# A decoder's first attention: the order of a round on TensorE, deeper by one round, and half of the values moved into rounds 2 and 3

### What is the reference?

```python
def _L0_attn_ref(query, Wq, Wk, Wv, Wp, bp):
    q = jnp.einsum('bnd,hde->bhne', query, Wq) * scale
    k = jnp.einsum('bmd,hde->bhme', query, Wk)
    v = jnp.einsum('bmd,hde->bhme', query, Wv)
    logits = jnp.einsum('bhne,bhme->bhnm', q, k)
    attn = jax.nn.softmax(logits, axis=-1)
    out = jnp.einsum('bhnm,bhme->bnhe', attn, v)
    ...
    return jnp.dot(out, Wp) + bp
...
x = x + _L0_attn_ref(_layernorm(x, axis=-1), L0_attn_Wq, L0_attn_Wk, L0_attn_Wv, L0_attn_Wp, L0_attn_bp)
x = x + _L0_xattn_ref(ctx_768, _layernorm(x, axis=-1), mask_BxS2_bk0, ...)
```

### What was edited?

In a round p from 3 on, TensorE now runs turn_probs(p - 2), project(p + 1), project_out(p - 5), scores(p), weigh(p - 3). The third and fourth values products run after project(3) and in round 3, both through bank 7, and weigh(0) waits for their copies. Context values and the first turn now come after the second pair's scores. ScalarE and VectorE take their work in a matching order; among it ScalarE makes the exponentials of heads 2 and 3 before it copies the context's output values (`VO`), and VectorE's copy of the fourth values product stands behind low(4).

```diff
@@ -494,9 +494,10 @@
                 mt, half = u // 2, u % 2
                 if u == 1:
                     pe.wait_ge(S["a_gl"], 2)
-                if u >= 2:
-
-                    pe.wait_ge(S[("a_vc_act", "a_vc_dve")[u % 2]], 1)
+                if u == 2:
+                    pe.wait_ge(S["x_voc"], HX)
+                if u == 3:
+                    pe.wait_ge(S["a_vc_act"], 2)
                 mm(pb(bank), XF[:, mt * P:(mt + 1) * P], WV[:, half * 512:(half + 1) * 512]).then_inc(S["a_v"], 1)
 
             def scores(p):
@@ -522,7 +523,7 @@
                     if p >= 1:
                         pe.wait_ge(S[("a_ptc_dve", "a_ptc_act")[j]], p)
                     else:
-                        pe.wait_ge(S[("a_vc_act", "a_vc_dve")[j]], 2)
+                        pe.wait_ge(S[("a_vc_act", "a_vc_dve")[j]], 1)
                     for mt in range(NT):
                         for i in range(NT):
                             last = turn(pb(3 + j, mt * N + i * P, mt * N + (i + 1) * P),
@@ -535,6 +536,8 @@
                 pe.wait_ge(S["a_ptc_act"], p + 1)
                 if p == 0:
                     pe.wait_ge(S["x_klc"], 1)
+                    pe.wait_ge(S["a_vc_act"], 2)
+                    pe.wait_ge(S["a_vc_dve"], 2)
                 if p >= 1:
                     pe.wait_ge(S["a_on"], p)
                 for mt in range(NT):
@@ -612,21 +615,28 @@
             pe.wait_ge(S["a_wv_in"], 16)
             values(0, 3)
             values(1, 4)
-            values(2, 3)
-            values(3, 4)
             project(2)
+            scores(1)
             context_values()
-            scores(1)
+            turn_probs(0)
             context_keys_turn()
-            turn_probs(0)
-            for p in range(2, PAIRS):
+            project(3)
+            values(2, 7)
+            scores(2)
+            for p in range(3, PAIRS):
+                turn_probs(p - 2)
                 if p < PAIRS - 1:
                     project(p + 1)
+                if p == 3:
+                    values(3, 7)
+                if p >= 5:
+                    project_out(p - 5)
                 scores(p)
-                turn_probs(p - 1)
-                weigh(p - 2)
-                if p >= 3:
-                    project_out(p - 3)
+                weigh(p - 3)
+            turn_probs(PAIRS - 2)
+            project_out(PAIRS - 5)
+            weigh(PAIRS - 3)
+            project_out(PAIRS - 4)
             turn_probs(PAIRS - 1)
             weigh(PAIRS - 2)
             project_out(PAIRS - 3)
@@ -1021,34 +1031,39 @@
 
             def copy_values(u):
                 act.wait_ge(S["a_v"], u + 1)
-                A(VA[:, u * 512:(u + 1) * 512], pb(3), ACT.Copy).then_inc(S["a_vc_act"], 1)
+                A(VA[:, u * 512:(u + 1) * 512], pb(3 if u == 0 else 7), ACT.Copy).then_inc(S["a_vc_act"], 1)
 
             act.wait_ge(S["x_k"], 1)
             A(SQC[:, :], pb(5), ACT.Square).then_inc(S["x_sq"], 1)
             act.wait_ge(S["x_vt"], 1)
             A(VTX[:, :], pb(7), ACT.Copy).then_inc(S["x_vtc"], 1)
-            for p in range(PAIRS):
-                if 2 <= p < PAIRS - 1:
+            copy_values(0)
+            exps(1)
+            high(2)
+            exps(2)
+            exps(3)
+            act.wait_ge(S["x_vo"], 1)
+            for hd in (1, 0):
+                A(VO[:, 6 * hd * D:(6 * hd + MT) * D], pb((7, 5)[hd]), ACT.Copy).then_inc(S["x_voc"], 1)
+            copy_probs(0)
+            act.wait_ge(S["x_knT"], 1)
+            A(KXH[:, 0:M], pb(5), ACT.Copy, scale=col("xw", "gcol", 6, 7)).then_inc(S["x_khc"], 1)
+            high(3)
+            copy_values(2)
+            exps(4)
+            exps(5)
+            for p in range(3, PAIRS):
+                copy_probs(p - 2)
+                if p < PAIRS - 1:
                     high(p + 1)
-                if p == 0:
-                    copy_values(0)
-                else:
-                    exps(2 * p)
-                if p == 1:
-                    act.wait_ge(S["x_knT"], 1)
-                    A(KXH[:, 0:M], pb(5), ACT.Copy, scale=col("xw", "gcol", 6, 7)).then_inc(S["x_khc"], 1)
+                exps(2 * p)
+                if p == PAIRS - 1:
+                    copy_out(p - 3)
                 exps(2 * p + 1)
-                if p == 0:
-                    copy_values(2)
-                    high(2)
-
-                    act.wait_ge(S["x_vo"], 1)
-                    for hd in (1, 0):
-                        A(VO[:, 6 * hd * D:(6 * hd + MT) * D], pb((7, 5)[hd]), ACT.Copy).then_inc(S["x_voc"], 1)
-                if p >= 1:
-                    copy_probs(p - 1)
-                if p >= 2:
-                    copy_out(p - 2)
+                if p < PAIRS - 1:
+                    copy_out(p - 3)
+            copy_probs(PAIRS - 2)
+            copy_out(PAIRS - 3)
             copy_probs(PAIRS - 1)
             copy_out(PAIRS - 2)
             copy_out(PAIRS - 1)
@@ -1310,42 +1325,42 @@
 
             def copy_values(u):
                 dve.wait_ge(S["a_v"], u + 1)
-                V.tensor_copy(VA[:, u * 512:(u + 1) * 512], pb(4)).then_inc(S["a_vc_dve"], 1)
+                V.tensor_copy(VA[:, u * 512:(u + 1) * 512], pb(4 if u == 1 else 7)).then_inc(S["a_vc_dve"], 1)
 
             for p in range(PAIRS):
+                if p >= 2:
+                    copy_probs(p - 2)
+                if p >= 1:
+                    invert_sums(2 * p - 1)
                 if 1 <= p < PAIRS - 1:
                     low(p + 1)
+                if p == 3:
+                    copy_values(3)
                 maximum(2 * p)
+                maximum(2 * p + 1)
                 if p == 0:
-                    maximum(1)
                     low(1)
                     dve.wait_ge(S["x_sq"], 1)
                     o.did(V.reduce_sum(SS[:, 0:8], SQC[:, :].rearrange("p (n e) -> p n e", e=EX), AX.X))
                     o.wait()
                     V.tensor_scalar(SS[:, 0:8], SS[:, 0:8], 1.0 / EX, 1e-16, ALU.mult, ALU.max).then_inc(S["x_ss"], 1)
                     copy_values(1)
-                    invert_sums(0)
+                invert_sums(2 * p)
+                if p == 0:
                     dve.wait_ge(S["x_rr"], 1)
                     V.tensor_tensor(KN[:, 0:M].rearrange("p (n e) -> p n e", e=EX), pb(5).rearrange("p (n e) -> p n e", e=EX),
                                     RR[:, 0:8].rearrange("p (n o) -> p n o", o=1).broadcast_to([P, 8, EX]),
                                     ALU.mult).then_inc(S["x_kn"], 1)
-                if p == 0:
-                    copy_values(3)
-                else:
-                    maximum(2 * p + 1)
-                if p >= 1:
-                    copy_probs(p - 1)
-                if p >= 1:
-                    invert_sums(2 * p)
-                if p == 1:
+                if p == 2:
                     dve.wait_ge(S["x_khc"], 1)
                     V.scalar_tensor_tensor(out=KXL[:, 0:M], in0=pb(5), scalar=col("xw", "gcol", 6, 7),
                                            in1=KXH[:, 0:M].bitcast(f32), op0=ALU.mult,
                                            op1=ALU.subtract).then_inc(S["x_klc"], 1)
-                invert_sums(2 * p + 1)
                 if p == 4:
                     dve.wait_ge(S["a_wqk2_in"], 32)
                     V.tensor_scalar(mkb[:, :], mk8[:, :], -1.0, 1e30, ALU.add, ALU.mult).then_inc(S["b_mk"], 1)
+            copy_probs(PAIRS - 2)
+            invert_sums(2 * PAIRS - 1)
             copy_probs(PAIRS - 1)
             dve.wait_ge(S["a_y"], 1)
             for i in range(NT):
```

### Where does the old version spend its time?

One profiled execution on the slowest core, in us unless ns is written; L12 is line 12 of the kernel. 1 busy time (PEld: TensorE's weight loads), 2 busy tenths in 40 slices (PEclk: granted clock), 3 DMA queues, 4 the chain that ended last, 5 costly groups with the idle time before them and its releaser, 6 DMA issues.

```text
span 182.3 us, 3353 instructions; the slowest of 8 cores (178.6 to 182.3 us)
## 1 busy us (share of the span) xinstructions
PE 168.1 (92%) x1190; PEld 123.0 (67%) x1195; DVE 108.4 (59%) x306; ACT 103.0 (56%) x249; POOL 77.5 (43%) x145
## 2 busy tenths in 40 slices
PE   7679999999999789998999989899999999999992
PEld 2365776677656446977999756546766656599992
DVE  2606566666833375477975755499897221576675
ACT  2427496666661646456975645745775863383330
POOL 2302737666680428982940111399940000133340
PEclk9978999999999999999999999999999999999999
DMA  5799989400000000000000150000000000000000
GB/s 117 190 406 323 339 275 348 153 23 4 0 0 4 0 0 0 4 0 0 0 4 4 29 216 4 0 0 0 0 4 0 0 4 0 0 0 5 0 0 29
DMA packets 2995, 11.31 MB, mean 62 GB/s; under 512 B 322, under 2 KB 1475, under 8 KB 2212
## 3 DMA queue, kind: packets, MB, share of 16 engines
q1 hardware_dynamic: 2980, 11.11, 18.5%
HBM read 10.98 MB, written 0.13 MB: 61 GB/s over the span
## 4 chain that ended last, share of the span: by engine, by line
PE 66%; DVE 14%; ACT 6%; POOL 5%; DMA 4%; issue 2%; SPq 1%; DVEq 0%
PE PP L235 60%; DVE e_max L1649 4%; DMA a_wqk<-in_wqk 4%; POOL a_probs L404 3%; PE PP L528 2%; DVE a_negmax L1295 2%; PE PP L678 2%; ACT a_probs L1000 2%; PE PP L472 1%; ACT e_probsT L1212 1%; POOL rstd L366 1%; DVE pack_start L1467 1%; DVE a_probsT L1302 1%; ACT a_qk_high L993 1%; POOL b_inv_norms L366 1%
## 5 line engine op out<-in xcount | busy, mean ns | idle before, releaser
L366 POOL TENSOR_TENSOR rstd<-bn_mean_var,minus_half 128x2 f32<-128x2 f32 (+1 forms) x6 | 4.5, 756 | 43.5 <-DVE bn_mean_var L1242 42.7
L235 PE MATMUL PP<-ones_for_clock 128*128 128x512 bf16 x74 | 20.5, 407 | 1.7 <-POOL ones_for_clock L389 1.3
L1212 ACT ACTIVATE e_probsT<-PP 128x512 f32<-128x512 f32 x32 | 17.7, 600 | 6.6 <-PE PP L235 6.0
L1000 ACT ACTIVATE a_probs<-PP,a_negmax 128x256 f32<-128x256 f32 x32 | 14.8, 473 | 8.8 <-DVE a_negmax L1295 8.8
L1649 DVE TENSOR_REDUCE e_max<-PP 128x2 f32<-128x1024 f32 x16 | 18.9, 1220 | 1.4 <-PE PP L235 1.3
L404 POOL TENSOR_SCALAR a_probs<-a_probs,a_recip 128x256 f32<-128x256 f32 x32 | 15.0, 487 | 11.0 <-DVE a_recip L1307 11.0
L1467 DVE SCALAR_TENSOR_TENSOR pack_start<-PP,router,pack_start 128x128 f32<-128x128 f32 x50 | 14.3, 344 | 4.9 <-PE PP L235 4.7
L235 PEld LDWEIGHTS PP<-ones_for_clock 128*128 128x128 bf16 x79 | 7.5, 103 | 10.7 <-issue 4.3
L1295 DVE TENSOR_REDUCE a_negmax<-PP 128x2 f32<-128x512 f32 x16 | 10.3, 683 | 5.8 <-PE PP L235 5.8
L235 PE MATMUL PP<-e_q_with_max,e_k_stacked 128*128 128x256 f32 x64 | 12.8, 305 | 0.0
L457 POOL TENSOR_TENSOR hidden<-silu,up 128x256 f32<-128x256 f32 x9 | 6.7, 740 | 14.3 <-ACT silu L1130 14.3
(11 more groups left out here) (268 smaller groups left out, 446.8 us busy)
## 6 DMA issues: line engine op xcount, KB each, us to landing
c_w<-in_w SPq DMA_DIRECT2D x2, 1024.0 KB, 13.5
pack_fw<-in_fw SPq DMA_DIRECT2D x1, 1104.0 KB, 26.7
f_gate<-in_fg SPq DMA_DIRECT2D x1, 1088.0 KB, 15.6
f_up<-in_fu SPq DMA_DIRECT2D x1, 1088.0 KB, 5.1
pack_cw<-in_cw SPq DMA_DIRECT2D x1, 1028.0 KB, 18.5
pack_ew<-in_ew SPq DMA_DIRECT2D x1, 838.0 KB
a_wqk<-in_wqk SPq DMA_DIRECT2D x1, 768.0 KB
pack_aw<-in_aw SPq DMA_DIRECT2D x1, 768.0 KB, 11.0
```

The source lines that it names most:

```text
L235: return mm_(o, l, r, start=first, stop=last)
L366: nc.gpsimd.tensor_tensor(dst, src, halves[:, 0:src.shape[1]], ALU.pow).then_inc(done, 1)
L1000: last = A(PA[h % 4][:, i * N:(i + 1) * N], pb(h % 3, i * N, (i + 1) * N), ACT.Exp, bias=NMXA[:, 2 * h + i:2 * h + i + 1], accum_out=SUMA[ ...
L1212: A(PTE[k][:, 2 * j * N:(2 * j + 2) * N], pb(turned_bank(u)), ACT.Exp, scale=1.0 / math.sqrt(EY)).then_inc(S["e_exp"], 1)
```

### How fast was the old version?

| What | Value |
|---|---|
| time, median of 3 runs | 182.9 us (182.28 to 183.67) |
| the profiled execution's own time | 184.28 us |
| its span, slowest core (core 0) | 182.3 us |
| spans of the other cores | 178.6 to 180.3 us |
| PE (matmul) busy | 168.1 us (92%) |
| PEld (weight load) busy | 123.0 us (67%) |
| DVE (VectorE) busy | 108.4 us (59%) |
| ACT (ScalarE) busy | 103.0 us (56%) |
| POOL (GpSimd) busy | 77.5 us (43%) |
| chain of work that ended last | PE 66%, DVE 14%, ACT 6%, POOL 5%, DMA 4% |

### What did the forecast say?

The prediction took TensorE's own work to limit the steady rounds, so only waits around them could move. From 182.9 us it took 2.3 us of gains and added 2.6 us of new waits: 183.2 us, range 181.4 to 184.8.

### Faster or slower?

The kernel needs nearly the same time, 0.42% more.

| What | Before | After |
|---|---|---|
| time, median of 12 runs each | 182.67 us | 183.44 us |
| ratio, 95% interval | | 1.0042 (1.0022 to 1.0063) |
| the profiled execution's own time | 184.28 us | 183.4 us |
| its span, slowest core | 182.3 us (core 0) | 181.4 us (core 2) |
| PE / DVE / ACT / POOL busy | 168.1 / 108.4 / 103.0 / 77.5 us | 166.4 / 109.0 / 102.8 / 77.3 us |

Slower runs are left out of the ratios: one after (203.97 us, granted clock 0.82 on one die) and, among the experiments, 202.55 us (values copy early), 185.83 and 185.8 us (context copies first) and 184.5 us (maxima first). The forecast was 183.2 us.

A forecast was written before the change was run, and what follows sets the result against it.

The forecast's parts named there:

- First new wait: TensorE before the turn of the context's keys waits 1.5 us for ScalarE's first copy, behind four exponentials, ending near 23.4.
- Second new wait: TensorE at weigh(0) waits 1.1 us for VectorE's fourth values copy behind low(4): copy ends at 31.6, TensorE arrives at 30.5.
- What the order removes: All gains of the deeper order on TensorE, waits for GpSimd included: about 2.3 us, an estimate.
- The waits for GpSimd's scaling: Turns waiting for GpSimd, 0.58 us at 27.5 and 0.26 us at the last pair, were to go.
- the last pair's turns: These turns were to find some 4 us of other products ahead of them, covering their chain.
- The other 1.2 us of the 2.3: Gain put on split pairs' halves no longer running apart and second-pair scores scattered among context products, within the 2.3 us.
- the scattering of the second pair's scores among the context's products: Before the change these scores lie scattered there; ending this was counted within the 2.3 us, with no size of its own.
- the steady rounds are limited by TensorE's own work, which the change keeps: From 34.5 to 47.9 us PE is always busy, so only waits ahead of and behind these rounds can move.
- The sum: 182.9 - 2.3 + 2.6 = 183.2 us; the attention's last product ends at about 57.7 where clock-keeping products began at 57.55.
- The way to slower: Both new waits come in full, no old idle time is given back: 185.5 us; slower by over 1% had chance 0.18.

The follow-up runs named there:

- values copy early: Changed kernel with VectorE's copy of the fourth values product put ahead of low(4) and the probability copy: 183.95 us, 1.0039 of before.
- context copies first: Changed kernel with ScalarE's two copies of the context's output values put ahead of the exponentials of heads 2 and 3: 183.77 us, 1.0033 of before.
- maxima first: Changed kernel with context and fourth values copies early and, from round 3, VectorE's two maxima ahead of low(p + 1): 182.6 us, 0.9944 of before.

### Why was the prediction right, and where it was not?

**The main cause of the measured outcome.** The new order gives TensorE about 2.8 us and takes 2.97 us back in two new waits. In the stretch from the first values product to the end of the attention, a core took 41.28 us before and 41.44 us after. The waits are 1.49 us ahead of the turn of the context's keys, for copies that ScalarE makes behind four exponentials, and 1.48 us ahead of the first weighted sums, for the copy of the fourth values product, which VectorE makes behind low(4), the low part of the fifth pair. With both copies put earlier the stretch took 40.03 us, and the mean span of cores without a low clock was 178.27 us for 179.52 us before on the same chip; the time, 182.6 us, was 0.9970 of before (0.9937 to 1.0003), not clear of the noise. Those two waits are therefore why the change was not faster in its stretch. Over half of the 2.8 us stays out even without them: 0.45 us of the two waits was left, and 0.74 us of new waits came behind a ring of ScalarE and VectorE, told below.

**First new wait, forecast 1.5 us: right,** in size (1.49 us), place and releaser: TensorE, ahead of the turn of the context's keys, waits for the copies of the context's output values, which ScalarE makes behind four exponentials. Exponentials and TensorE's arrival both came about 0.2 us later than forecast, which leaves the wait as it was.

**Second new wait, ahead of the first weighted sums, forecast 1.1 us: right in mechanism, 0.4 us too small.** It measured 1.48 us. TensorE came 0.1 us later than forecast. The copy that it waits for ended about 0.3 us later, at the end of a chain of exponentials, probability copy, high(4) and low(4) over two engines, and the sums started 0.15 us behind the copy's end, which the forecast put at nothing.

**What the order removes, forecast 2.3 us: 0.5 us too small, and in part of other parts.** It measured 2.8 us (2.97 - 0.16). The waits for GpSimd's scaling, 1.10 us in all, went as forecast, and the last pair's turns found enough ahead of them. The other 1.2 us of the 2.3 had no row behind it. Of its two reasons one held: three groups of turns that these waits cut in two took 1.24 us each beside the wait and take 0.93 to 0.97 us whole, some 0.9 us in all. But the scattering of the second pair's scores among the context's products was worth nothing: from project(2) to the end of the first turns TensorE took 4.7 us before and 4.9 us after, wait not counted.

**The step that failed: "the steady rounds are limited by TensorE's own work, which the change keeps".** First, the work was not kept: a round took 4.45 us before and 4.26 us after with the same products. The order of before changes the shape of the array's products four times a round (projection 128*128, scores 64*128, turns 128*128, sums 128*64, output 128*128), the new one three times. With that order alone in the kernel before, scores started every 4.25 us; that the shape and nothing else of the order does it was not tested apart. The Trainium skill, "TensorEngine Tiling (Array Packing)", section "Tiling Modes", says that a change of tiling mode drains the engine. The trace agrees in kind: turns took 1.02 us ahead of the narrower sums and 0.94 us ahead of the equally shaped projection. Second, TensorE was not the only limit of the rounds. The split of a projection (high on ScalarE, low on VectorE), the first maximum, four exponentials, two copies and the next high form a ring of 4.54 us in which ScalarE and VectorE wait for each other in turn, and exponentials started every 4.53 or 4.54 us already before. A PE that is busy 13.40 of 13.40 us was read as the only limit; it does take all its time for its own work there, but it runs ahead of a slower ring, by 0.09 us more each round, and the attention ended before the ring could hold it. A faster TensorE is held. The row order alone, which makes TensorE's rounds shorter than the ring, made the kernel slower: 184.06 us, 1.0065 of before (1.0045 to 1.0086), with 3.4 us of waits. With both copies early and VectorE's maxima taken ahead of low, the exponentials left the 4.54 us pace, which shows the ring; the stretch fell only from 40.03 to 39.81 us, as TensorE then waited for low.

**The sum.** 183.2 us forecast, 183.44 us measured. That it is so near is in part luck. The forecast added 0.3 us, in which errors of both signs met: the gain was 0.5 us larger and the second wait 0.4 us; in the stretch 0.16 us came. Between the medians lie 0.77 us, and the forecast started from 182.9 us where the kernel before then took 182.67 us. By its own terms the attention's end moves to 57.55 + 0.3 = 57.85 us and not to the 57.7 us that it states. Of the 0.77 us only 0.16 us are shown. With the two new waits filled with clock-keeping products (products that only keep TensorE busy) the mean span of cores without a low clock was 179.86 us, for 179.73 us before on the same chip, which says the same. What is left falls on the slowest of eight cores, in 4 of 11 executions one with a low clock; filling the waits did not change that (1.0021, 0.9980 to 1.0062), and it stays open.

**The way to slower** (185.5 us, no idle time given back) did not come about: 2.8 us were given back.

### What carries over to other kernels?

An engine that shows no idle time in a steady stretch need not be its only limit: another can lie so close that a faster engine gains little. Look at the period at which each engine repeats, start to start: the one whose period stays the same when another's order changes is the pace, and it can be a ring through two engines none of which is busy all the time (here 4.54 us, with ScalarE idle 1.36 us and VectorE over 1 us in each round).

When work is moved to later, follow in each engine's order what now stands ahead of the copy that frees its bank or feeds its reader; both new waits here came from copies put behind work that they didn't need. A wait taken away alone can come back downstream: of 1.49 us 0.7 came back, of 1.48 us 0.45.

Group products of the same shape on TensorE, but expect a gain only where TensorE sets the pace.

### What did the runs show of the hardware?

- An order with one change of product shape less in a round took 4.26 us in place of 4.45 us, with PE shown as busy throughout; the saving is seen only start to start. Eight turns cut in two by a wait took 1.24 us beside the wait, whole ones 0.93 to 0.97 us.
- With the context's copies ahead of the exponentials, a wait of 2.05 us was followed by a granted clock of 0.50 (1.2 GHz) on four of eight cores, at a loss of 1.6 to 1.7 us each, and on the other four the clock stayed at 1.00. Two waits of 1.49 us, 8.4 us apart, left the clock at 1.00 on all eight cores of the profile.
- As the slowest of eight cores counts, a fall that hits each core in 34 of 80 cases decided all ten executions: that kernel's cores without a low clock were faster than those of before (mean 178.9 against 179.5 us) and the kernel was not.
